# Attention scores computed from the 32 rows of each head, two heads in turn

**Profile.** The page is one execution under the profiler, slowest core; times in us unless marked ns, Lnnn a source line. Parts: engine busy times, 40 slices in busy tenths (PEclk is TensorE's granted clock), DMA queues, the critical chain, the costliest instruction groups (busy, mean ns, idle before and its releaser), DMA issues. The chain is left out here.

```text
span 2037.8 us, 38298 instructions
## 1 busy us (share of the span) xinstructions
PE 1690.8 (83%) x13328; PEld 1456.3 (71%) x13328; DVE 1641.0 (81%) x4347; ACT 1281.9 (63%) x3089; POOL 477.5 (23%) x539
## 2 busy tenths in 40 slices
PE   2678888898888889888888988898898888988775
PEld 2567777777777777777777777777777777877654
DVE  4458888887888888788888878888887888888573
ACT  1237576685757668575766857576685766658473
POOL 0312140222214022221402222140232214022200
PEclk7889999999999999999999999999999999999887
DMA  5033041423304142330414233041423303141220
GB/s 154 21 78 84 32 93 48 109 64 88 84 32 98 44 109 63 89 84 32 99 43 109 64 88 84 32 100 41 110 63 88 85 32 91 51 104 22 63 53 11
DMA packets 74078, 144.58 MB, mean 71 GB/s; under 512 B 11296, under 2 KB 30496, under 8 KB 73888
## 3 DMA queue, kind: packets, MB, share of 16 engines
q1 hardware_dynamic: 73888, 142.13, 26.5%
HBM read 66.59 MB, written 8.39 MB: 37 GB/s over the span
## 5 line engine op out<-in xcount | busy, mean ns | idle before, releaser
L1129 ACT ACTIVATE probsT_hi<-turned 128x512 f16<-128x512 f32 x512 | 296.7, 590 | 208.5 <-PE mixed L704 124.1
L976 DVE CUSTOM_DVE_ANT_0 masked<-back,adj_b 128x512 f32<-128x512 f32 x512 | 347.4, 683 | 75.9 <-PE back L682 34.8
L982 DVE SCALAR_TENSOR_TENSOR probsT_lo<-turned,probsT_hi 128x512 f16<-128x512 f32 x512 | 343.0, 686 | 51.8 <-ACT probsT_hi L1129 49.9
L1122 ACT ACTIVATE masked<-masked,minus_top 128x512 f32<-128x512 f32 x512 | 370.4, 723 | 16.6
L689 PE MATMUL turned<-ident,masked 128*128 128x128 f32 x2048 | 315.5, 281 | 24.0 <-DVE probsT_lo L982 14.6
L704 PE MATMUL mixed<-v_parts,probsT_hi 128*128 128x96 bf16 x2048 | 236.9, 209 | 61.7 <-DVE probsT_lo L982 59.9
L689 PEld LDWEIGHTS turned<-ident,masked 128*128 128x128 f32 x2048 | 233.8, 143 | 68.5 <-ACT masked L1122 31.1
L682 PE MATMUL back<-k_stack,q_stack 128*128 128x512 f32 x512 | 229.4, 471 | 62.0 <-DVE top L976 58.9
L704 PEld LDWEIGHTS mixed<-v_parts,probsT_hi 128*128 128x128 f16 x2048 | 178.7, 99 | 109.5 <-DVE probsT_lo L982 65.7
L704 PE MATMUL mixed<-v_parts,probsT_lo 128*128 128x96 bf16 x2048 | 234.3, 208 | 0.0
L1188 POOL TENSOR_TENSOR norm_var<-norm_mv,eps 128x4 f32<-128x4 f32 x64 | 12.8, 200 | 802.4 <-DVE norm_mv L789 802.4
(11 more groups left out here) (179 smaller groups left out, 4483.2 us busy)
## 6 DMA issues: line engine op xcount, KB each, us to landing
adj_f<-in_adj SPq DMA_DIRECT2D x64, 256.0 KB, 4.9
adjT_f<-in_adjT SPq DMA_DIRECT2D x16, 1024.0 KB, 7.8
adj_b<-in_adj SPq DMA_DIRECT2D x16, 1024.0 KB, 5.5
q_stack<-bT_hi SPq DMA_DIRECT2D x128, 128.0 KB, 2.3
q_stack<-bT_lo SPq DMA_DIRECT2D x128, 128.0 KB, 2.4
k_stack<-g_hi SPq DMA_DIRECT2D x128, 128.0 KB, 2.4
k_stack<-g_lo SPq DMA_DIRECT2D x128, 128.0 KB, 2.4
x<-in_x SPq DMA_DIRECT2D x16, 512.0 KB, 4.1
```

What stands on the lines that cost most here:

```text
L976: back.drain(nv.tensor_tensor_reduce(out=masked[:, t % SLOTS], in0=back.tile(u)[:], in1=adj_b[:, t % 4], scale=1.0, scalar=-3e38, op0=ALU. ...
L982: turned.drain(nv.scalar_tensor_tensor(probsT_lo[:, t % 2], turned.tile(t)[:], PROB_SCALE, probsT_hi[:, t % 2], ALU.mult, ALU.subtract), t)
L1122: act(masked[:, t % SLOTS], masked[:, t % SLOTS], ACT.Exp, bias=minus_top[:, t:t + 1], accum_out=prob_sum[:, t:t + 1]).then_inc(exp_done.s ...
L1129: act(probsT_hi[:, t % 2], turned.tile(t)[:], ACT.Copy, scale=PROB_SCALE).then_inc(probsT_upper.semaphore, 1)
```

**Starting point.**

| | before |
|---|---|
| median time | 2036.87 us (2036.68 to 2037.06, 2 runs) |
| profiled execution: its own time, its span | 2039.67 us, 2037.8 us |
| mean granted TensorE clock | 0.951 of full speed |
| TensorE matmuls busy | 1690.8 us (83%), 13328 instructions |
| TensorE weight loads busy | 1456.3 us (71%) |
| VectorE busy | 1641.0 us (81%) |
| ScalarE busy | 1281.9 us (63%) |
| GpSimd busy | 477.5 us (23%) |
| DMA | 144.58 MB; share of the 16 engines 26.5% |
| of it into the stacks | 4 x 128 issues of 128 KB, 2.3 to 2.4 us from issue to landing |

**Reference program.**

```python
def _L2_gnn_ref(x, adj_matrix, bond_matrix, Wq, bq, Wk, bk, Wv, bv, Wo, bo, seq_len):
    ...
    q, k, v = (proj(Wq, bq), proj(Wk, bk), proj(Wv, bv))     # 8 heads of 32 dimensions
    scores = jnp.einsum('bhqd,bhkd->bhqk', q, k) * SCALE
    mask = (adj_matrix + bond_matrix)[:, None, :, :]         # both are adj here
    scores = scores * mask
    attn = jax.nn.softmax(scores, axis=-1)
    ctx = jnp.einsum('bhqk,bhkd->bhqd', attn, v)
    ctx = ctx.transpose(0, 2, 1, 3).reshape(b, seq_len, EMBED_DIM)
    return jnp.einsum('bse,fe->bsf', ctx, Wo) + bo
```

**Modification.** A pair of units is now two neighbouring heads on the same query tile. For each pair TensorE makes six products over 32 rows straight from the queries and keys: high-high of both heads, then high-low of both, then low-high of both, the two heads reading from neighbouring groups of 32 rows and writing to the two `back` banks. The low-times-low term is no longer made. The stacks, their DMAs and their semaphores go. A pair starts when both banks are free; each bank is filled at its third product. The order of units, the layout of `mixed` and what reads it, and every position in `WHEN` change; the first norm of a graph is taken much earlier in VectorE's list, with a semaphore for each of the two `x` buffers.

```diff
 WHEN = {
     "tensor": {
...
-        "keys": [-10, -9],
-        "values": [-8, -7],
-        "scores": [-4, -2, 0, 2, 4, 5, 9, 16, 17, 20, 24, 27, 31, 35, 36, 44, 45, 48, 50, 54, 61, 63, 66, 72, 74,
-            76, 82, 83, 84, 91, 101, 105],
-        "probs": [1, 6, 7, 11, 15, 18, 22, 25, 29, 32, 34, 38, 40, 41, 51, 52, 56, 58, 62, 65, 70, 73, 77, 80, 86,
-            87, 94, 95, 103, 107, 109, 112],
-        "context": [10, 12, 13, 14, 23, 26, 28, 30, 33, 37, 42, 43, 47, 49, 55, 59, 60, 64, 69, 71, 78, 81, 85, 89,
-            96, 97, 99, 106, 108, 111, 114, 115],
...
+        "keys": [-8, -7],
+        "values": [-5, -4],
+        "scores": [0, 3, 7, 12, 18, 23, 30, 35, 41, 45, 50, 59, 65, 74, 80, 91],
+        "probs": [4, 6, 8, 11, 14, 17, 20, 21, 24, 27, 29, 32, 36, 38, 40, 43, 46, 52, 54, 57, 62, 63, 68, 70, 75,
+            77, 82, 84, 88, 93, 95, 98],
+        "context": [9, 10, 13, 15, 19, 22, 25, 26, 28, 31, 34, 37, 42, 44, 47, 51, 55, 56, 60, 61, 66, 67, 72, 76,
+            81, 83, 89, 92, 94, 97, 100, 101],
...
     "vector": {
-        "norm0": [-187],
+        "norm0": [-297],
...
-        "scores": [-5, -3, -2, -1, 3, 5, 6, 11, 13, 20, 22, 27, 28, 31, 34, 35, 38, 41, 43, 45, 50, 53, 57, 59, 60,
-            65, 68, 72, 78, 80, 84, 86],
...
+        "scores": [-3, -2, 1, 2, 7, 8, 12, 13, 17, 21, 25, 28, 30, 31, 35, 37, 40, 41, 44, 46, 54, 55, 59, 61, 64,
+            66, 73, 74, 79, 80, 85, 88],
...
     "sync": {
...
-        "stack": [-13, -10, -9, -8],
...
-        stacks = [sb("q_stack", [P, 2, DT, N], F32R), sb("k_stack", [P, 2, DT, N], F32R)]
...
-        x_loaded, adjT_loaded, edge_w_loaded, adj_b_loaded = (
-            signal(n, DMA) for n in ("x_loaded", "adjT_loaded", "edge_w_loaded", "adj_b_loaded"))
+        x_loaded = [sem(f"x_loaded{i}") for i in range(2)]
+        adjT_loaded, edge_w_loaded, adj_b_loaded = (
+            signal(n, DMA) for n in ("adjT_loaded", "edge_w_loaded", "adj_b_loaded"))
         adj_loaded = [signal(f"adj_loaded{i}", NTILE // 2 * DMA) for i in range(2)]
         stored = signal("stored", DMA)
-        PAIR_DMAS = 8
-        stacked = [signal(f"stacked{i}", 2 * PAIR_DMAS * DMA) for i in range(2)]
-
...
+        def unit_of(t):
+
+            group, row = t // 8, t % 2
+            return group % 2, group // 2 * 2 + row, t % 8 // 2
+
         def head_of(t):
-
-
-            return (t // 4) % 2 * PER_TILE + t // 8
+            mt, j, _ = unit_of(t)
+            return mt * PER_TILE + j
+
+        def head_rows(t):
+            j = unit_of(t)[1]
+            return slice(j * HD, (j + 1) * HD)
...
-            def stack(b, j):
-
-
-                if j >= 2:
-                    for t in (8 * (j - 1) - 2, 8 * (j - 1) - 1):
-                        back.wait_drained(sp, b, B_SCORES + t)
-                for which, groups, first in ((0, "hhll", B_QUERIES), (1, "hlhl", B_KEYS)):
-                    if j == 0:
-                        for t in range(DT):
-                            back.wait_drained(sp, b, first + t)
-                    for g, part in enumerate(groups):
-                        src = (qk_hi if part == "h" else qk_lo)[which]
-                        sp.dma_start(stacks[which][HD * g:HD * (g + 1), j % 2].bitcast(F32),
-                                     src[HD * j:HD * (j + 1)].bitcast(F32)).then_inc(
-                                         stacked[j % 2].semaphore, DMA)
-
...
-            def scores(b, t):
-                j, mt, qt = t // 8, t // 4 % 2, t % 4
-                if t % 8 == 0:
-                    wait(pe, stacked[j % 2], b, (j // 2 + 1) * PAIR_DMAS * DMA)
-                u = B_SCORES + t
-                back.wait_free(pe, b, u)
-                back.fill(nc.tensor.matmul(back.tile(u)[:], stacks[0][:, j % 2, mt, cols(qt)],
-                                           stacks[1][:, j % 2, mt, :], start=True, stop=True), u)
+            def scores(b, p):
+                if p == 0:
+                    for first in (B_QUERIES, B_KEYS):
+                        for t in range(DT):
+                            back.wait_drained(pe, b, first + t)
+                for t in (2 * p, 2 * p + 1):
+                    back.wait_free(pe, b, B_SCORES + t)
+                for i, (q, k) in enumerate(((qk_hi, qk_hi), (qk_hi, qk_lo), (qk_lo, qk_hi))):
+                    for t in (2 * p, 2 * p + 1):
+                        mt, _, qt = unit_of(t)
+                        rows = head_rows(t)
+                        last = nc.tensor.matmul(back.tile(B_SCORES + t)[:], q[0][rows, mt, cols(qt)],
+                                                k[1][rows, mt, :], start=(i == 0), stop=(i == 2))
+                        if i == 2:
+                            back.fill(last, B_SCORES + t)
 
...
-                dst = mixed.tile(t // 4)[:, (t % 4) * PARTS * HD:(t % 4 + 1) * PARTS * HD]
+                q, row = t % 4 // 2, t % 2
+                dst = mixed.tile(t // 4)[:, 2 * q * PARTS * HD:2 * (q + 1) * PARTS * HD].rearrange(
+                    "p (c h d) -> p h c d", c=PARTS, h=2)[:, row]
                 for k in range(NTILE):
-                    v = v_parts[:, k, head_of(t)].rearrange("p c d -> p (c d)")
+                    v = v_parts[:, k, head_of(t)]
...
-                wait(ve, x_loaded, b, DMA)
+                ve.wait_ge(x_loaded[b % 2], (b // 2 + 1) * DMA)
+                wait_for_earlier_batches(ve, norm0.prep_done, b)
...
-                                                   in1=adj_b[:, t % 4], scale=1.0, scalar=-3e38, op0=ALU.mult,
+                                                   in1=adj_b[:, unit_of(t)[2]], scale=1.0, scalar=-3e38, op0=ALU.mult,
...
-                head = head_of(4 * h)
-                dst = ctx_n[:, :, head * HD:(head + 1) * HD]
-                src = mixed.tile(h)[:, 0:NTILE * PARTS * HD].rearrange("p (q c d) -> p q d c", q=NTILE, c=PARTS)
+                head, q = head_of(4 * h), unit_of(4 * h)[2]
+                dst = ctx_n[:, q:q + 2, head * HD:(head + 2) * HD]
+                src = mixed.tile(h)[:, 0:NTILE * PARTS * HD].rearrange("p (q c e) -> p q e c", q=2, c=PARTS)
...
+                if norm is norm0:
+                    wait_for_earlier_batches(gp, norm.done, b)
```

More of the change, by code:

```diff
@@ L103 @@
-        "scores": [-4, -2, 0, 2, 4, 5, 9, 16, 17, 20, 24, 27, 31, 35, 36, 44, 45, 48, 50, 54, 61, 63, 66, 72, 74,
-            76, 82, 83, 84, 91, 101, 105],
-        "probs": [1, 6, 7, 11, 15, 18, 22, 25, 29, 32, 34, 38, 40, 41, 51, 52, 56, 58, 62, 65, 70, 73, 77, 80, 86,
-            87, 94, 95, 103, 107, 109, 112],
-        "context": [10, 12, 13, 14, 23, 26, 28, 30, 33, 37, 42, 43, 47, 49, 55, 59, 60, 64, 69, 71, 78, 81, 85, 89,
-            96, 97, 99, 106, 108, 111, 114, 115],
-        "turn_ctx": [116, 117],
@@ L110 @@
[L110 to L113, removed]
+        "turn0": [-148, -147],
+        "project0": [-134, -131, -130, -129],
+        "aggregate0": [-127, -126, -123, -112],
+        "edges1": [-95, -89],
+        "nodes1": [-80, -79],
+        "expand1": [-75, -70, -64, -59],
+        "turn1": [-57, -55, -50, -49],
+        "contract1": [-43, -42, -41, -38],
+        "edges2": [-32, -29],
+        "nodes2": [-24, -23],
@@ new lines @@
+        "turn2": [-16, -15],
+        "queries": [-12, -11],
+        "keys": [-8, -7],
[5 more added lines that the diff above has]
+            81, 83, 89, 92, 94, 97, 100, 101],
@@ L114 @@
+        "turn_ctx": [102, 103],
+        "output2": [106, 107],
+        "turn3": [110, 111],
+        "project3": [114, 115],
+        "aggregate3": [118, 119],
     },
     "vector": {
-        "norm0": [-187],
[L117 to L124, removed]
@@ L125 @@
-        "expand1": [-78, -76, -71, -68],
+        "norm0": [-297],
+        "masks": [-168, -162, -151, -147],
+        "turn0": [-159, -156],
+        "edge_masks": [-141, -139, -138, -111],
+        "aggregate0": [-135, -131, -124, -118],
+        "update0": [-134, -129, -120, -115],
+        "norm1": [-114],
+        "edges1": [-96, -91],
+        "nodes1": [-86, -85],
+        "expand1": [-81, -76, -69, -66],
         "norm_r": [-64],
-        "turn1": [-63, -61, -58, -57],
-        "contract1": [None, -47, None, -46],
+        "turn1": [-63, -62, -57, -56],
@@ L129 @@
+        "contract1": [None, -48, None, -47],
         "edges2": [-41, -39],
[L130 to L137, removed]
-        "scores": [-5, -3, -2, -1, 3, 5, 6, 11, 13, 20, 22, 27, 28, 31, 34, 35, 38, 41, 43, 45, 50, 53, 57, 59, 60,
-            65, 68, 72, 78, 80, 84, 86],
-        "probs": [0, 4, 7, 8, 15, 18, 23, 24, 26, 29, 32, 33, 36, 37, 42, 44, 47, 49, 54, 55, 61, 64, 67, 69, 74,
-            75, 79, 83, 85, 89, 91, 92],
@@ L142 @@
-        "weigh": [10, 30, 46, 52, 62, 82, 90, 94],
+        "nodes2": [-36, -35],
+        "norm2": [-30],
+        "turn2": [-24, -23],
+        "queries": [-19, -18],
+        "keys": [-14, -12],
+        "keep": [-11],
+        "values": [-10, -9],
+        "value_parts": [-8, -6],
```

(63 more changed lines are left out.)

**Effect.** The kernel now needs 4.1% more time.

| | before | after |
|---|---|---|
| median time | 2036.87 us | 2120.51 us (2118.46 to 2122.55, 2 runs) |
| ratio after / before | | 1.0411, 95% interval 1.0366 to 1.0455 |
| profiled execution: its own time, its span | 2039.67 us, 2037.8 us | 2122.55 us, 2120.8 us |
| mean granted TensorE clock | 0.951 | 0.940 |
| TensorE matmuls busy | 1690.8 us (83%) | 1800.3 us (85%) |

The kernel is slower by 4.1%. The page after, parts 1 and 5: first the busy time of each engine, then the groups that answer to the earlier trace rows, the transposes of `masked`, and the transposes of `work` behind the last norm of a graph.

What follows compares the result with a forecast made beforehand. The prediction took TensorE (83% busy) and VectorE (81%) to bound the kernel together. Half of 59 us of slots, plus 20 us of waits, less 30 us, was given as about +20 us; it forecast 2048 us, between 1990 and 2135 us.

Steps and rivals of the forecast that it cites:

- within 2%: Whole kernel: time within 2% of before, chance 0.48; faster by over 2% had 0.17, slower by over 2% 0.35.
- the +11 us forecast: Whole kernel: the predicted 2048 us against the time before; the written terms came to about +20 us.
- The terms of the sum: Whole kernel: half of 59 us of TensorE slots, plus 20 us of waits, less 30 us, about +20 us.
- The two row groups overlap: Score products on TensorE: both row groups work at the same time, held more likely than not; otherwise +187 us.
- A pair is three steps of 0.23 us with a tail of 0.25 us: Score products on TensorE: a pair takes 0.94 us busy against 0.90, or 0.69 us of issue slots against 0.46.
- The +10 us of busy time: Score products on TensorE: +0.04 us busy a pair, +10 us over 256 pairs, if row groups overlap.
- Only half of the added slots show: TensorE issue slots for score products: half of the added 59 us lengthens the kernel.
- Waits for the banks grow by tens of us: TensorE and VectorE around score products: needing both banks at once lengthens waits of 58.9 and 34.8 us; 20 us counted.
- The early norm and the new order give 30 us back: TensorE idle time: moving a graph's first norm and reordering take up about a tenth of 347 us, some 30 us.
- The stacks cost almost nothing on the path: Stack transfers before score products: in 500 us the products waited only 0.3 us for them.
- The strongest rival: products taking turns, 2130 us: Score products don't overlap, TensorE is the only bound, most of 187 us shows, about 2130 us; no chance of its own.

**Why the range held and the sum did not.**

The main cause of the slowdown is TensorE's own time for the scores: three steps of products over 32 rows, and the way into and out of them, in place of two products over 128 rows for each pair of units. With the pairs, the order and everything else of the change kept, but one product over 128 rows for each unit, the kernel took 2055.6 us instead of 2120.5: 65 of the 84 us. They come apart in two: the same two steps over 32 rows instead of 128 cost 42 us (2098.1 us with one product for each unit in one row group, 2097.5 us with two products for each unit in two row groups), and the third step costs the other 23 us. The rest is order and pairs (13.8 us, from 2041.8 us with the old order and direct full-height products to 2055.6 us), and about 5 us that lie within the uncertainty of the measurement.

The prediction was 2048 us within 1990 to 2135 us, with "within 2%" the likeliest class. 2120.5 us is inside the range, but the likeliest class was wrong and the +11 us forecast was a fraction of the measured +84 us. The terms of the sum come to about +20 us, and no term stands behind the 9 us between them and the +11. That the range held is luck: its upper end was set for products that take turns, and they did not. Point by point:

- *The two row groups overlap.* Right. Both heads start a median 3 to 6 ns apart, and with both heads put into one row group the kernel took 2287.3 us, 167 us more. The Trainium skill says the same, "TensorEngine Tiling (Array Packing)", section "Tiling Modes": tiles run loads and matmuls independently; the trace agrees, with the weight loads of the two heads a median 3 to 5 ns apart as well.
- *A pair is three steps of 0.23 us with a tail of 0.25 us, so +10 us of busy time or +59 us of slots.* This step failed. From the second products to the third it is 0.23 us as said, but the sum had nothing for entering and leaving 32-row products. The first score product starts 0.11 us later behind a product with the values and 0.17 us later behind a transpose than it did at full height, the first full-height matmul behind the pair starts 0.09 us later, and behind products of 512 columns in the first layers the first step of a pair is longer too (0.31 us and more instead of 0.23 us). Measured from the matmul ahead to the one behind, two steps at 32 rows take 0.21 to 0.29 us longer than two at full height, in the mean 0.27 us a pair, 69 us of TensorE's slots over 256 pairs, more than the third step's 59 us. With one product for each unit and only the height changed from 128 to 32 rows, the kernel went from 2055.6 to 2098.1 us; 20 to 40 us of that by graphs at equal clock, the rest with a lower granted clock. The same section of the Trainium skill states that changing the tiling mode drains TensorE; the late starts on both sides of a pair agree with that.
- *The +10 us of busy time.* It was read from the time in which at least one score product runs, which also counts what runs beside it. That time rose by 22 us (229.4 to 251.6 us). With each moment given to the matmul that started first, the score products' part rose by 85.6 us (153.2 to 238.8 us).
- *Only half of the added slots show.* About right, but of too few slots. Between the kernel with full-height products and the changed one, about 129 us of slots (0.50 us a pair, by the shortest distances) cost 65 us, half. The more TensorE is loaded the less is hidden: another 175 us of slots, with both heads in one row group, cost 167 us. In busy time, TensorE had 109.5 us more than before, idle time took up 26.5 us, and 83.0 us showed.
- *Waits for the banks grow by tens of us.* Wrong. TensorE's idle time before score products fell from 62.0 to 45.9 us, and VectorE's wait for score products before masking rose by 7 us (34.8 to 41.9). Giving each product its own bank wait, at full height, took TensorE's idle time there from 45.6 to 18.9 us, but only 2.8 us off the kernel, within the uncertainty.
- *The early norm and the new order give 30 us back.* Wrong in sign. With the products at full height, pairs and new order cost 13.8 us. The wait that grew is that of TensorE for the last norm of a graph: 75.9 us in the old order, 97.7 us with the new one, in the changed kernel and with products at full height alike. That the new order, with its pairs, brought it is shown; which of the moved positions did, was not tried.
- *The stacks cost almost nothing on the path.* Right. Without them and with the old order the kernel took 2041.8 us, ratio 1.0011 (0.9996 to 1.0026), though 67 of 144.6 MB of DMA are gone.
- *The strongest rival: products taking turns, 2130 us.* Its time came near, its mechanism did not occur. Products that do take turns cost 2287.3 us: that rival was priced too low. It too left out the way in and out, and 2130 us has half of its 187 us where the words say most.

The granted clock, 0.951 before and 0.940 after, isn't the main cause: full-height products in the new order had 0.942 and took 65 us less. In graphs that spent the same 10.2 us at 1.2 GHz the changed kernel took 124.3 us and the one with full-height products 120.1 us (medians), 4.2 us a graph or 67 us over 16.

**What to carry to other kernels.**

Short products in parallel row groups pay only if the group of them is long enough to carry the change of height on both sides: here each pair ran the products of two heads in the same 0.23 us steps, but paid about 0.27 us to get in and out and 0.23 us for a third step, in exchange for copies that no engine had waited for. Before trading DMA work for engine work, look at who waits for the DMA; if nobody does, the trade has no income, and on an engine that is busy for 83% of the span half of the added slots show, or more. When products change shape in a timeline, count starts to starts, from the matmul ahead to the one behind, not the products' own steps.

**What the runs showed of the hardware.**

A product with 512 F32R columns takes 0.23 us from start to start at 32 rows as at 128: height saves no time in itself. (With six products in a row in one row group, the steps behind the first one are 0.22 to 0.24 us at full clock; the first is 0.30 to 0.34 us.) Two such products in neighbouring row groups start 3 to 6 ns apart (medians).

Weight loads no longer run ahead over the boundary. At full height in the new order the first load behind a pair starts as early as 2 ns behind the start of the last score product; in the changed kernel it never starts earlier than 312 ns behind it, and its matmul starts only 1 to 5 ns after it. Weight loads, first of the full-height kernel, whose last score product starts at 1020.66, then of the changed kernel, whose last score products start at 1026.53:

```profile
1020.32 0.30 PEld L672 LDWEIGHTS back<-g_hi,bT_hi 128*128 128x128 f32 x2
1020.66 0.59 PEld L679 LDWEIGHTS turned<-ident,masked 128*128 128x128 f32 x4
```

```profile
1026.30 0.18 PEld L674 LDWEIGHTS back<-g_hi,bT_lo 32*128 32x128 f32 x2
1026.85 0.42 PEld L683 LDWEIGHTS turned<-ident,masked 128*128 128x128 f32 x4 [0.36 <-issue]
```

And the granted clock fell from 0.942 to 0.925 when one full-height product for each unit became one of 32 rows, with the same count and columns; what makes the chip grant less was not looked into.
